# Cross-attention with four key groups: the last chunk laid out by batch, its text sums placed earlier, context loaded in two pieces

### What does this kernel compute?

```python
B, S, C = (16, 128, 320)          # x; the context is 16 x 128 x 512
HEADS, HD = 20, 16
N_TXT, N_OBJ, N_OTH, N_IP = (77, 4, 4, 43)   # rest of the 128 context rows
q = _heads(x @ to_q_w)
h_txt = _sdpa(q, _heads(ehs_txt @ to_k_w), _heads(ehs_txt @ to_v_w))
h_obj = _sdpa(q, _heads(ehs_obj @ to_k_object_w), _heads(ehs_obj @ to_v_object_w))
h_oth = _sdpa(q, _heads(ehs_oth @ to_k_others_w), _heads(ehs_oth @ to_v_others_w))
h_ip = _sdpa(q, _heads(ehs_ip @ to_k_ip_w), _heads(ehs_ip @ to_v_ip_w))
out = _merge(h_txt) + _merge(h_obj) + _merge(h_oth) + _merge(h_ip)
return out @ to_out_w + to_out_b + x
```

### What does the change do?

In the last chunk, batch 0 now lies on partitions 0 to 63 and batch 1 on 64 to 127, for queries, keys and scores alike. Its query projection and its keys are computed for each batch by itself; its scores take 8 matmuls of 120 columns instead of 8 of 77 and 8 of 43; its small scores are one matmul for both batches, with zeros in the other batch's places. Its maxima, differences and copies keep their engines, in other shapes, and some PSUM banks are dealt out anew. Its text sums stand ahead of the wait for the logarithms instead of behind the second product of maxima. The context is loaded in two pieces, with the first half of the text keys' weights between them, and VectorE copies those weights ahead of the small contexts.

```diff
         q_pad = sb("q_pad", [128, 2 * 128])
-        qs = [sb(f"qs{c}", [128, EB, S]) for c in range(NC)]
+        qs = [sb(f"qs{c}", [128, EB, S] if c < 2 else [128, 2, S]) for c in range(NC)]
         qt = [sb(f"qt{c}", [128, EB, S]) for c in range(2)]
-        qu = [sb(f"qu{c}", [XC[c], B, S]) for c in range(NC)]
+        qu = [sb(f"qu{c}", [128, B, S] if c < 2 else [128, S]) for c in range(NC)]
         kx = sb("kx", [128, 2, 2, B, S])
         kp = sb("kp", [128, 2, 2, S])
-        kn = sb("kn", [128, B, N_TXT])
+        kn = sb("kn", [128, N_BIG])
         ks_part = sb("ks_part", [128, C])
         k_small = sb("k_small", [128, 2 * B, N_SML, HP])
-        k_small2 = sb("k_small2", [XC[2], B, N_SML, HP])
+        k_small2 = sb("k_small2", [128, N_SML, B * HP])
         p_small = sb("p_small", [128, NC * BLOCK])
...
         def turned_at(c):
-            return ps[:, 3 + c, 0:T2]
+            return ps[:, 3 + c, 0:T2 if c < 2 else S]
         def keys_at(c):
             return ps[:, (6, 7, 4)[c], 0:T2]
         def scores_at(n):
-            return pair_of((0, 2, 6, 0, 6)[n])
+            return pair_of((0, 2, 0, 6)[n])
+
+        def last_scores_at(b):
+            return pair_of((0, 2)[b])
         def turned_scores(n):
-            return pair_of((0, 2, 0, 2)[n])
+            return pair_of((6, 2, 0, 2)[n])
         def maxima_at(c):
-            return ps[:, (0, 7)[c], 0:S]
+            return ps[:, 7, 0:S]
...
             first, width = (0, N_BIG) if g is None else GROUPS[g]
+            if n == 4:
+                return view(last_scores_at(0)[:, 0, first:], (2 * S, 2 * EB), (1, width))
             at = scores_at(n)
-            if n == 4 and g == 1:
-                at, first = last_image_scores, 0
             return view(at[:, 0, first:], (S, 2 * EB), (1, width))
...
             sp.dma_start(xq[1][:, :], xq_d[128:256]).then_inc(x_in[1], 16)
-            sp.dma_start(cc[:, :], cc_d).then_inc(c_in, 16)
             for g in range(2):
-                sp.dma_start(wk[g][:, 0:KC * 128], wk_d[g][:, 0:KC * 128]).then_inc(w_k_half[g], 16)
-                sp.dma_start(wk[g][:, KC * 128:KC * 256], wk_d[g][:, KC * 128:KC * 256]).then_inc(w_k[g], 16)
+                for part in range(2):
+                    if g == 0:
+                        cols = slice(part * 2 * C_W, 2 * C_W if part == 0 else KC * (C_W + B * N_SML))
+                        sp.dma_start(cc[:, cols], cc_d[:, cols]).then_inc(c_in[part], 16)
+                    cols = slice(part * KC * 128, (part + 1) * KC * 128)
+                    sp.dma_start(wk[g][:, cols], wk_d[g][:, cols]).then_inc((w_k_half, w_k)[part][g], 16)
             for g in range(2):
...
                 rows = slice(0, XC[k])
-                mm = nc.tensor.matmul(turned_at(c), wq[rows, k, c * 128:(c + 1) * 128], xq[k][:, 0:T2],
-                                      start=(k == 0), stop=(k == 1))
+                if c == 2:
+                    for b in range(B):
+                        mm = nc.tensor.matmul(turned_at(2)[b * 64:b * 64 + XC[2], :], wq[rows, k, 256:C],
+                                              xq[k][:, b * S:(b + 1) * S], start=(k == 0), stop=(k == 1))
+                else:
+                    mm = nc.tensor.matmul(turned_at(c), wq[rows, k, c * 128:(c + 1) * 128], xq[k][:, 0:T2],
+                                          start=(k == 0), stop=(k == 1))
                 if k == 1:
...
             def image_step(c, k):
-                first, rows = (N_TXT, slice(0, 128)) if c < 2 else (0, slice(XC[2], 2 * XC[2]))
                 keys = view(cT[:, k, B * N_TXT:C_W], (N_IP, B), (1, WIDE))
-                mm = nc.tensor.matmul(key_columns(c, first, WIDE)[rows], k_weights(1, k, c), keys,
+                mm = nc.tensor.matmul(key_columns(c, N_TXT, WIDE), k_weights(1, k, c), keys,
                                       start=(k == 0), stop=(k == KC - 1))
                 if k == KC - 1:
                     mm.then_inc(k_done[c], 1)
             def last_keys():
-                for k in range(KC):
-                    text_step(2, k)
-                    image_step(2, k)
+                for g, (first, n) in enumerate(GROUPS):
+                    for k in range(KC):
+                        for b in range(B):
+                            at = g * B * N_TXT + b * n
+                            mm = nc.tensor.matmul(keys_at(2)[b * 64:b * 64 + XC[2], first:first + n], k_weights(g, k, 2),
+                                                  cT[:, k, at:at + n], start=(k == 0), stop=(k == KC - 1))
+                mm.then_inc(k_done[2], 1)
             def small_keys():
-                for c in range(NC):
-                    mm = nc.tensor.matmul(ks_turned[0:XC[c], c * B * N_SML:(c + 1) * B * N_SML],
-                                          ks_part[:, c * 128:c * 128 + XC[c]], sel_k[:, :], start=True, stop=True)
+                for c in range(2):
+                    nc.tensor.matmul(ks_turned[:, c * B * N_SML:(c + 1) * B * N_SML],
+                                     ks_part[:, c * 128:(c + 1) * 128], sel_k[:, :], start=True, stop=True)
+                for b in range(B):
+                    mm = nc.tensor.matmul(ks_turned[b * 64:b * 64 + XC[2], 2 * B * N_SML:(2 * B + 1) * N_SML],
+                                          ks_part[:, 256:C], sel_k[:, b * N_SML:(b + 1) * N_SML], start=True, stop=True)
                 mm.then_inc(k_small_done, 1)
             def small_scores():
-                for c in range(NC):
+                for c in range(2):
                     for b in range(B):
-                        keys = k_small[:, c * B + b, :, :] if c < 2 else k_small2[:, b, :, :]
                         to = view(small_at[:, c * BLOCK + b:], (B * HP, N_SML), (B, HP))
-                        mm = nc.tensor.matmul(to, qu[c][:, b, :], keys, start=True, stop=True)
+                        nc.tensor.matmul(to, qu[c][:, b, :], k_small[:, c * B + b, :, :], start=True, stop=True)
+                mm = nc.tensor.matmul(small_at[:, 2 * BLOCK:3 * BLOCK], qu[2][:, :], k_small2[:, :, :].rearrange("p n h -> p (n h)"),
+                                      start=True, stop=True)
                 mm.then_inc(s_small, 1)
...
                 for e in range(2):
-                    for b in range(B):
-                        i = e * B + b
-                        for j in range(2):
-                            for at, g in ((scores_at(4), 0), (last_image_scores, 1)):
-                                rows, n = strip_of(g, j), GROUPS[g][1]
-                                mm = nc.tensor.matmul(at[:, j, i * S:i * S + n], qs[2][rows, i, :], kn[rows, b, 0:n],
-                                                      start=True, stop=True)
+                    for j in range(2):
+                        for b in range(B):
+                            rows = strip_of(b, j)
+                            mm = nc.tensor.matmul(last_scores_at(b)[:, j, e * 2 * S:e * 2 * S + N_BIG], qs[2][rows, e, :],
+                                                  kn[rows, :], start=True, stop=True)
                 mm.then_inc(s_done[4], 1)
...
             pe.wait_ge(sub_small, 1)
-            pe.wait_ge(sub_2, 1)
+            pe.wait_ge(sub_2, 2)
             pe.wait_ge(kp_set, 1)
...
             act.wait_ge(k_done[2], 1)
-            for g in range(2):
-                rows, n = slice(g * XC[2], (g + 1) * XC[2]), GROUPS[g][1]
-                nc.scalar.activation(kn[rows, :, 0:n], keys_at(2)[rows].rearrange("p (b t) -> p b t", b=B)[:, :, 0:n],
-                                     ACT.Copy).then_inc(k_out[2], 1)
+            nc.scalar.activation(kn[:, :], keys_at(2)[:, 0:N_BIG], ACT.Copy).then_inc(k_out[2], 1)
             scores_out(2)
...
             nc.scalar.activation(vs_part[:, :], vs_at, ACT.Copy).then_inc(vs_out, 1)
-            act.wait_ge(sub_2, 2)
+            act.wait_ge(sub_2, 4)
             nc.scalar.activation(p_2[:, :, :].rearrange("p i k -> p (i k)"), p_2[:, :, :].rearrange("p i k -> p (i k)"),
...
-            def last_differences(g):
-                nc.vector.tensor_tensor(of_group(p_2, g), score_blocks(4, g), over_keys(m_g, 4, g), ALU.add).then_inc(sub_2, 1)
+            def last_differences(b):
+                blocks = slice(b * EB, (b + 1) * EB)
+                for g, (first, n) in enumerate(GROUPS):
+                    nc.vector.tensor_tensor(p_2[:, blocks, first:first + n], view(last_scores_at(b)[:, 0, first:], (2 * S, EB), (1, n)),
+                                            view(of_unit(m_g, 4, g)[:, blocks], (1, EB), (0, n)), ALU.add).then_inc(sub_2, 1)
...
             nc.vector.memset(q_pad[:, :], 0.0).then_inc(q_cleared, 1)
+            weights_in_heads(0, 0)
             dve.wait_ge(c_cleared, 1)
-            dve.wait_ge(c_in, 16)
+            for part in range(2):
+                dve.wait_ge(c_in[part], 16)
             small = cc[:, KC * C_W:].rearrange("p (k g t) -> p k g t", k=KC, g=2)
             for g in range(2):
```

(50 more changed lines are left out.)

### Where does the old version spend its time?

The page is one execution under the profiler, slowest core; times in us unless marked ns, Lnnn a source line. Parts: engine busy times, 40 slices in busy tenths (PEclk is TensorE's granted clock), DMA queues, the critical chain, the costliest instruction groups (busy, mean ns, idle before and its releaser), DMA issues.

```text
span 45.4 us, 1388 instructions; the slowest of 8 cores (44.8 to 45.4 us)
## 1 busy us (share of the span) xinstructions
PE 40.0 (88%) x566; PEld 30.1 (66%) x566; DVE 27.9 (61%) x76; ACT 20.4 (45%) x39; POOL 18.7 (41%) x45
## 2 busy tenths in 40 slices
PE   0999699999899997999999999999997799999500
PEld 0999565848699985749888438433895775786300
DVE  0770514145764969899596999957999991000800
ACT  0730163395200004279007699994959676004000
POOL 4994000999009997000899617000019940000000
PEclk9999999999999999999999999999999999999999
DMA  0179979999999999999989896200000000000062
GB/s 0 16 250 246 131 206 311 296 271 268 304 334 358 307 299 321 316 348 339 334 317 293 263 225 187 94 20 0 0 0 0 0 14 0 0 0 0 0 227 62
DMA packets 3397, 7.89 MB, mean 174 GB/s; under 512 B 384, under 2 KB 1536, under 8 KB 3392
## 3 DMA queue, kind: packets, MB, share of 16 engines
q1 hardware_dynamic: 3168, 7.59, 57.5%
q10 hardware_dynamic: 224, 0.23, 1.7%
HBM read 7.49 MB, written 0.33 MB: 172 GB/s over the span
## 4 chain that ended last, share of the span: by engine, by line
PE 55%; DMA 20%; DVE 8%; SPq 4%; issue 4%; ACT 2%; DVEq 1%
DMA wk<-in_wk 20%; PE ps L392 6%; PE ps L340 5%; PE ps L355 5%; PE ps L400 5%; PE ps L416 5%; PE ps L366 5%; PE ps L498 5%; PE ps L387 3%; PE ps L442 2%; PE ps L452 2%; PE ps L428 2%; ACT pT L690 2%; PE ps L477 2%; DVE p L843 2%
## 5 line engine op out<-in xcount | busy, mean ns | idle before, releaser
L906 POOL TENSOR_TENSOR s<-s,m_g 128x616 f32<-128x616 f32 (+1 forms) x4 | 3.8, 992 | 3.8 <-ACT s L612 3.8
L332 PE MATMUL ps<-xq,wq 128*128 128x256 f32 (+1 forms) x18 | 5.1, 409 | 0.4 <-DVE wq L776 0.4
L504 PE MATMUL ps<-zeros 128*128 128x64 bf16 x76 | 4.2, 242 | 1.1 <-DVE zeros L760 1.1
L504 PEld LDWEIGHTS ps<-zeros 128*128 128x128 bf16 x76 | 4.1, 131 | 1.1 <-DVE zeros L760 1.1
L332 PEld LDWEIGHTS ps<-xq,wq 128*128 128x128 f32 (+1 forms) x18 | 3.0, 190 | 2.1 <-ACT wq L639 0.7
L623 ACT ACTIVATE pT<-ps 128x1024 f32<-128x1024 f32 x4 | 3.9, 1016 | 0.5 <-PE ps L442 0.5
L355 PE MATMUL ps<-cc,wkh 128*128 128x154 f32 (+1 forms) x24 | 3.9, 304 | 0.2 <-DVE wkh L758 0.2
L752 DVE TENSOR_TENSOR res<-ps,xb 128x160 f32<-128x160 f32 (+1 forms) x3 | 1.0, 374 | 4.5 <-PE ps L498 4.5
L758 DVE COPY wkh<-wk 128x256 f32<-128x256 f32 x8 | 2.8, 400 | 1.5 <-DMA wk<-in_wk 1.5
L355 PEld LDWEIGHTS ps<-cc,wkh 128*128 128x128 f32 (+1 forms) x24 | 3.1, 172 | 0.8 <-DVE wkh L758 0.4
L919 POOL TENSOR_TENSOR p<-p_small,z_g 128x32 f32<-128x32 f32 x2 | 1.0, 516 | 5.7 <-DVE z_g L840 5.7
(11 more groups left out here) (104 smaller groups left out, 86.7 us busy)
## 6 DMA issues: line engine op xcount, KB each, us to landing
wks<-in_wks SPq DMA_DIRECT2D x2, 640.0 KB, 11.1
wv<-in_wv SPq DMA_DIRECT2D x2, 640.0 KB, 15.5
wvs<-in_wvs SPq DMA_DIRECT2D x2, 640.0 KB, 15.4
wk<-in_wk SPq DMA_DIRECT2D x4, 256.0 KB, 8.9
xq<-in_xq SPq DMA_DIRECT2D x2, 288.0 KB, 5.2
cc<-in_cc SPq DMA_DIRECT2D x1, 512.0 KB, 7.5
wo<-in_wo SPq DMA_DIRECT2D x2, 160.0 KB
xn<-in_xn SPq DMA_DIRECT2D x1, 320.0 KB, 14.2
```

The source lines that it names most:

```text
L332: mm = nc.tensor.matmul(turned_at(c), wq[rows, k, c * 128:(c + 1) * 128], xq[k][:, 0:T2], start=(k == 0), stop=(k == 1))
L504: nc.tensor.matmul(ps[:, 7, 0:WARM], zeros[:, :], zeros[:, 0:WARM], start=True, stop=True)
L906: nc.gpsimd.tensor_tensor(of_group(s_1[:, n - 2, :, :], g), of_group(s_1[:, n - 2, :, :], g), over_keys(m_g, n, g), ALU.add).then_inc(s_su ...
```

### How fast was the old version?

| what | value |
|---|---|
| median of 3 runs | 47.4 us (46.74 to 50.47) |
| the profiled execution | 47.31 us, its span 45.4 us |
| spans of the 8 cores | 44.8 to 45.4 us |
| PE / DVE / ACT / POOL busy | 40.0 / 27.9 / 20.4 / 18.7 us |
| DMA | 7.89 MB, mean 174 GB/s |
| chain that ended last | PE 55%, DMA 20%, DVE 8%, ACT 2% |
| last chunk's keys on PE (L355, L366) | 16.32 to 17.58 us |
| last chunk's scores on PE (L428) | 20.16 to 21.28 us |
| reciprocal of the last chunk's sums (L840) | starts 33.47 us |
| transposes of the last chunk (L452) | 35.42 to 36.48 us |

### What happened to the run time?

The kernel now needs 0.96% more time.

The changed kernel took 47.53 us (median of 20 runs, 47.23 to 49.3), the kernel before 47.12 us on the same chip (20 runs, 46.74 to 50.47). The ratio is 1.0096, with a 95% interval of 1.0069 to 1.0124: slower by 1%, where 0.4 us faster was forecast. Every kernel has some executions more than 1.5% above its fastest; all ratios here, and all figures said to be of the counted runs, leave them out, while a median of times is of all runs. On another chip the same comparison gave 0.9994 (0.9937 to 1.0051).

What follows compares the result with a forecast made beforehand. TensorE was taken to bound 10.5 to 31.5 us, and again from the transposes (about 35.0 us) to the end. Start about 0, scores' gain lost, text sums' gain kept: 0.4 us off 47.4 gives 47.0 us, between 46.3 and 47.6.

Steps and rivals of the forecast that it cites:

- the early sums: Text sums, 0.78 us, move into VectorE's wait for the logarithm; last normalised probabilities ready at about 34.5 instead of 35.29.
- 0.4 us off 47.4: Sum for the whole kernel: only the moved text sums' gain is kept, giving 47.0 us.
- The same bytes still lie ahead of those weights: Start, text keys' second half at 12.03 us: earlier first half and shorter query projection run into the weights' wait; about 0.
- The last scores: Last chunk's scores on TensorE: 16 matmuls in 1.12 us become 8, so about 0.56 us goes.
- the second turn of maxima: TensorE reaches it half a microsecond early but waits for the logarithm of 30.60; the scores' gain is lost at 31.5.
- The last keys: 8 matmuls become 16 of half the columns, two at a time; 16.32 to 17.58 us should stay within 0.2 us.
- the strongest way to the other side: 16 last-key matmuls cost 0.15 us each as before: stage grows 1.2 us, kernel takes 48.2 us; slower had chance 0.08.

### Why was the prediction wrong?

The forecast was 47.0 us, 0.4 us faster than the 47.4 us that three runs had given for the kernel before; measured were 47.53 us against 47.12 (20 runs each), a ratio of 1.0096. That 47.53 us still lies between the 46.3 and 47.6 us that were named is luck: the time moved the other way. The gain from the early sums was there and of about the size forecast. What failed is the sum, "0.4 us off 47.4": it put everything else in the change at nothing, and two things weren't: the time outside the span, and the start. For a third, TensorE's longer code, a cost in the comparison isn't shown.

**The main cause of the slower time: 0.3 us outside the span.** The time of a run less the span of its slowest core is 1.94 us with the kernel before (1.89 to 2.04, 29 runs on two chips) and 2.21 to 2.24 us with the changed one, on both chips where it ran. The forecast took the change in the span for the change in the time. Part of it is tied to one GpSimd memset that the new layout of the small keys needs: with it moved to VectorE the time outside fell from 2.21 us (2.17 to 2.24, 5 runs) to 2.09 us (2.06 to 2.16, 8 runs). Put into the kernel before, with its semaphore and a VectorE wait for it, it gave 2.04 us in one run, which is no more than the longest of the kernel before. The other half is not explained: two more VectorE instructions gave nothing (1.91 us), 44 records of TensorE less left 2.23 us and one load less 2.22 us. What happens in this time no view shows.

**"The same bytes still lie ahead of those weights", so about 0.** This step failed too. The prediction held that loading the context in two pieces leaves the later weights where they were. The last copy of key weights started at 13.01 and 13.03 us in two kernels with one load and at 13.32 us with two on one chip, and at 12.94 us against 13.25 and 13.32 us on another; on one more, two kernels with one load had 13.29 and 13.40 us (means of eight cores, one profile each). The image keys waited 0.47 us for that copy on the slowest core. With one load put back, the second scores (the second of two equal products of 16 matmuls, behind the last chunk's keys) started at 17.32 us instead of 17.55, on the same chip. The early piece did bring the first half of the text keys forward; nothing that sets the end waited for them. With cores that differ by 0.5 us and more, 0.2 us is likely and its size isn't shown.

**No cost was put on more TensorE code.** Splitting matmuls by batch adds 44 records ahead of the second scores. TensorE halted there, always behind its 443rd record, on 5 of 8 cores, by 0.12 to 0.83 us in the execution of 47.57 us; where the halt was 0.4 us or more it went on 1.3 to 1.6 us after a 16 KB packet of the instruction queue had landed, carried while the data queue filled the DMA engines (100.7% of the 16). On the cores without a halt the packet had landed at 12.2 to 14.0 us. In the kernel before, the same place in the code comes a good microsecond later and no core halts; with 44 warm-up records taken away no core halts either. The Trainium skill, page "Runtime: NRT & Kernel Launch", section "Instruction fetch mechanics", has the code come in 16 KiB blocks over the sequencer's own DMA queue and calls the cost of a block boundary "mostly hidden". The trace agrees on the blocks (packets of 16 KB); with the DMA engines full the cost was not hidden, up to 0.83 us here. On the slowest core of that execution the halt of 0.40 us took the whole gain: the second scores start at 17.8 us and the transposes at 35.42 us in both kernels. Without it, though, the span would hardly have been shorter, because a core without a halt had 45.3 us against its 45.4 us: the halt ends at a time that the packet sets, so it falls mostly on cores that are ahead of the others. On one chip the slowest core's span was 45.0 us with the halt and 45.3 us with the 44 records taken away and the memset moved (medians of 5 and 8 runs). That the halt costs time in the comparison is therefore not shown; that it does in single executions is (a halt of 1.49 us, with a span of 46.1 us against 44.5 us on a core without).

**What was right.** The text sums moved into the wait for the logarithm free the transposes from VectorE: 0.35 us less idle time (0.60 to 0.25), and 0.33 us less from the second scores to the end of the span when they are moved alone in the kernel before (27.57 to 27.24 us). The ratio was then 0.9884 (0.9818 to 0.995), from two runs. The last scores became 0.4 us shorter (1.12 to 0.72 us; 0.56 was forecast), and as forecast this was lost at the second turn of maxima, which now stands idle 0.35 us for the logarithms' row: with all of the new layout, and no halt, the stretch is 27.21 us, with the sums alone 27.24 us. The last keys took 1.20 us as 16 matmuls, 1.26 us as 8; the strongest way to the other side, that each would cost as much as before, did not come about.

So inside the span 0.33 us were gained and 0.1 to 0.3 us given back ahead of the second scores, and about 0.3 us were added outside. Two chips fit this sum: the mean span of the cores fell by 0.06 to 0.34 us from the kernel before to the changed one and its variants, and the ratios were 0.9988 to 1.0063. On the first chip the kernel was 0.45 us slower, 0.3 us of it outside the span; where the rest comes from isn't known.

### What carries over to other kernels?

When a change has one part on the critical path and others beside it, time them one by one: the single moved instruction was the whole gain, and the edits that rode with it took that back. Time less span is a term of its own; look at it in every pair of runs, since no view of the profile shows it. In a kernel whose DMA engines are full, more TensorE instructions can halt it even where their matmuls are free: look for "issue" gaps between matmuls with no wait between them, and for where the instruction queue's packets land. And before a granted clock of 1.00 is believed, compare the length of the same matmuls on a core where it is known.

### What did the runs show of the hardware?

- TensorE's program of about 1,170 instructions was carried in part during the run, in four packets of 16 KB; with the data queues full the first landed at 12 us on some cores and at 17 us on others of the same execution. Where TensorE halted for 0.4 us or more, it went on 1.3 to 1.6 us after the landing.
- The same zeros written by VectorE instead of by GpSimd cost 0.12 us less outside the span (2.09 against 2.21 us), though GpSimd's memset lay inside the span.
- With a warm-up of 98 matmuls of 40 columns instead of 76 of 64, two of eight cores ran part of the first projection at half the clock. On one both levels were read: 634 ns for a matmul at a granted clock of 0.50, 379 ns at 1.00. On the other the trace has no clock record for the stretch and the view prints 1.00, while the matmuls took 632 ns.
